# Scores of the heads of 16: keys laid out by array half, pairs of 64-row matmuls, and a rotary exchange in quarters

**Profile.** The page is one execution under the profiler, slowest core; times in us unless marked ns, Lnnn a source line. Parts: engine busy times, 40 slices in busy tenths (PEclk is TensorE's granted clock), DMA queues, the critical chain, the costliest instruction groups (busy, mean ns, idle before and its releaser), DMA issues. The chain is left out here.

```text
span 3896.6 us, 38628 instructions
## 1 busy us (share of the span) xinstructions
PE 3756.3 (96%) x14392; PEld 2118.2 (54%) x14392; DVE 2031.0 (52%) x3331; ACT 951.7 (24%) x1946; POOL 938.7 (24%) x844
## 2 busy tenths in 40 slices
PE   7998999999999999999999889999999999999998
PEld 5665555555555555544444566666566655444443
DVE  6875332232232222333444668745544356999995
ACT  3443322222222222211101144423222222000000
POOL 4444433333333333300000245411011110000000
PEclk9999999999999999999999999999999999999999
DMA  4000000000000000100000100010100000111101
GB/s 172 28 1 11 28 1 28 28 1 27 1 28 27 1 27 1 28 19 11 11 22 11 48 1 12 1 48 1 32 11 26 6 2 10 33 37 39 33 27 43
DMA packets 83542, 89.63 MB, mean 23 GB/s; under 512 B 28304, under 2 KB 59408, under 8 KB 82720
## 3 DMA queue, kind: packets, MB, share of 16 engines
q1 hardware_dynamic: 83360, 87.16, 7.3%
HBM read 82.96 MB, written 4.19 MB: 22 GB/s over the span
## 5 line engine op out<-in xcount | busy, mean ns | idle before, releaser
L1364 PE MATMUL pp<-HT,W 128*128 128x512 f32 (+2 forms) x3904 | 1331.3, 494 | 29.7 <-DMA HT<-x_T 13.9
L1364 PEld LDWEIGHTS pp<-HT,W 128*128 128x128 f32 (+1 forms) x3904 | 633.7, 191 | 626.3 <-issue 608.7
L1364 PE MATMUL ou<-W,OT 128*128 128x512 f32 x1920 | 852.0, 595 | 10.4 <-DVE X L1279 9.7
L1364 PEld LDWEIGHTS ou<-W,OT 128*128 128x128 f32 x1920 | 355.1, 190 | 436.6 <-issue 399.9
L902 POOL TENSOR_TENSOR E<-E,small 128x512 f32<-128x512 f32 x256 | 264.4, 1054 | 1146.9 <-DVE small L1262 1146.9
L1279 DVE TENSOR_TENSOR X<-X,ou 128x512 f32<-128x512 f32 x448 | 303.4, 681 | 432.7 <-PE ou L1364 432.1
L874 POOL TENSOR_TENSOR SW<-SW,AUX 128x512 f32<-128x512 f32 x160 | 203.4, 1271 | 556.1 <-ACT SW L933 556.0
L1190 DVE TENSOR_TENSOR QT<-pp,AUX 128x512 f32<-128x512 f32 x128 | 88.5, 692 | 429.8 <-ACT SW L933 429.8
L941 ACT ACTIVATE E<-E 128x512 f32<-128x512 f32 x256 | 161.3, 630 | 593.3 <-DVE E L1252 351.9
L932 ACT ACTIVATE SW<-pp 64x512 f32<-64x512 f32 x224 | 122.6, 548 | 727.6 <-PE pp L1364 726.5
L1364 PEld LDWEIGHTS pp<-W,HT 128*128 128x128 f32 x2304 | 267.4, 192 | 17.0 <-issue 15.8
(11 more groups left out here) (103 smaller groups left out, 3878.1 us busy)
## 6 DMA issues: line engine op xcount, KB each, us to landing
W<-cross_q SPq DMA_DIRECT2D x8, 1024.0 KB, 5.6
W<-cross_o SPq DMA_DIRECT2D x8, 1024.0 KB, 8.6
HT<-x_T SPq DMA_DIRECT2D x4, 1024.0 KB, 11.7
X<-x_tok SPq DMA_DIRECT2D x4, 1024.0 KB, 15.8
HT<-ctx_T SPq DMA_DIRECT2D x4, 1024.0 KB, 16.0
HT<-ctx_T SPq DMA_DIRECT2D x16, 256.0 KB, 4.8
out<-X SPq DMA_DIRECT2D x4, 1024.0 KB, 4.3
W<-w1T SPq DMA_DIRECT2D x7, 512.0 KB, 4.0
```

The source lines that it names most:

```text
L1364: ins = pe.matmul(ps, lhsT, rhs, start=i == 0, stop=i == len(pairs) - 1)
```

**Old kernel.**

| what | value |
|---|---|
| measured time, median of 3 (lowest to highest) | 3896.3 us (3895.36 to 3899.04) |
| span of the profiled execution | 3896.6 us |
| PE busy | 3756.3 us (96%) |
| DVE busy | 2031.0 us |
| ACT busy | 951.7 us |
| POOL busy | 938.7 us |
| first and last start of the score matmuls of 16-channel heads (line 1428), two stages together | 30.4 and 2536.0 us |
| PE and DVE busy in 2400 to 2500 us, in the second of these stages | 94.34 and 80.55 us |

**Reference program.**

```python
q = (x @ Wq).reshape(B, S, 32, 16); k = (x @ Wk).reshape(B, S, 8, 16); v = (x @ Wv).reshape(B, S, 8, 16)
q, k = rope(q), rope(k)            # rope(t) = t*cos + concat(-t[..., 8:], t[..., :8])*sin
scores = einsum("bkgqd,bksd->bkgqs", q, k) / 4     # 4 query heads share a key head
attn = softmax(where(causal, scores, -inf))
out = einsum("bkgqs,bksd->bkgqd", attn, v) @ Wo
x = layernorm(x + out)             # then cross-attention and a feed-forward block, the same way
```

**Modification.** The partitions of queries and keys are ordered anew: four key heads on the lower 64 partitions and four on the upper 64, and in each half 32 partitions of first channels before 32 of second channels. `Kbd` has 256 columns, since each half of the array holds its own four heads. A unit's scores are four matmuls with 64 rows and 256 columns, alternating between the lower and the upper rows and between the two banks; both banks are reported full after the second pair. The rotary exchange is four copies of 32 partitions in place of two of 64, with as many columns as before. The copy of the turned probabilities writes the same 512 columns in another order. The weights are permuted and the constants built to match.

```diff
-        own_head = part(8)
+        own_head = part(4)
...
-                pool.tensor_tensor(Kbd[:, r % 2, :].rearrange("p (g k) -> p g k", g=8),
-                                   KT[:, b * SEQ:(b + 1) * SEQ].unsqueeze(1).to_broadcast([P, 8, SEQ]),
-                                   own_head.unsqueeze(2).to_broadcast([P, 8, SEQ]),
+                pool.tensor_tensor(Kbd[:, r % 2, 0:256].rearrange("p (g k) -> p g k", g=4),
+                                   KT[:, b * SEQ:(b + 1) * SEQ].unsqueeze(1).to_broadcast([P, 4, SEQ]),
+                                   own_head.unsqueeze(2).to_broadcast([P, 4, SEQ]),
                                    ALU.mult).then_inc(s_kbd, 1)
...
+            def swap_quarters(r, u, n):
+
+                if r >= 2:
+                    act.wait_ge(s_rope, r - 1)
+                for at, of in ((0, 32), (32, 0), (64, 96), (96, 64)):
+                    ins = act.activation(SW[at:at + 32, r % 2, 0:n], bank("pp", u)[of:of + 32, 0:n], ACT.Copy)
+                return ins
...
-                    swap_halves(st.rope, st.q, 512).then_inc(by_act["pp"], 1)
+                    swap_quarters(st.rope, st.q, 512).then_inc(by_act["pp"], 1)
                     act.wait_ge(full["pp"], st.kv.n + 1)
-                    swap_halves(st.rope + 1, st.kv, P)
+                    swap_quarters(st.rope + 1, st.kv, P)
...
+                        elif unit.task.kind == HD16:
+                            dst = PT[:, unit.n % 2, i * 512:(i + 1) * 512].rearrange("p (b h q) -> p h b q", b=2, h=2)
+                            src = bank("tr", u)[:, :].rearrange("p (h b q) -> p h b q", h=2, b=2)
...
+                    if task.kind == HD16:
+                        pe.wait_ge(s_kbd, unit.kbd + 1)
+                        ps = [take("sc", u) for u in st.sc]
+                        for i in range(2):
+                            for t in range(2):
+                                rows = slice(64 * t, 64 * t + 64)
+                                ins = pe.matmul(ps[t][:, 256 * i:256 * i + 256], QT[rows, unit.i, 2 * i:2 * i + 2, :],
+                                                Kbd[rows, unit.kbd % 2, 0:256], start=True, stop=True)
+                                if i:
+                                    ins.then_inc(full["sc"], 1)
+                        continue
                     for i, u in enumerate(st.sc):
                         ps = take("sc", u)
-                        if task.kind == HD16:
-                            pe.wait_ge(s_kbd, unit.kbd + 1)
-                            b = unit.i
-                            ins = pe.matmul(ps[:, :], QT[:, b, 2 * i:2 * i + 2, :],
-                                            Kbd[:, unit.kbd % 2, :], start=True, stop=True)
```

More of the change, by code:

```diff
@@ L1422, in _ @@
                         pe.wait_ge(s_rope, unit.rope_done)
+                    if task.kind == HD16:
[9 more added lines that the diff above has]
+                        continue
                     for i, u in enumerate(st.sc):
                         ps = take("sc", u)
-                        if task.kind == HD16:
-                            pe.wait_ge(s_kbd, unit.kbd + 1)
-                            b = unit.i
-                            ins = pe.matmul(ps[:, :], QT[:, b, 2 * i:2 * i + 2, :],
-                                            Kbd[:, unit.kbd % 2, :], start=True, stop=True)
-                        elif task.kind == CROSS0:
+                        if task.kind == CROSS0:
                             for b in range(GB):
@@ L1584, in constants @@
     c["causal"] = np.where(np.arange(SEQ)[None, :] > (p % SEQ)[:, None], np.float32(FUTURE), np.float32(0))
-    c["own_head"] = (((p % 64) // 8)[:, None] == np.arange(8)[None, :]).astype(np.float32)
+    c["own_head"] = (((p % 32) // 8)[:, None] == np.arange(4)[None, :]).astype(np.float32)
     c["iota"] = (p[:, None] + P * np.arange(4)[None, :]).astype(np.float32)
@@ L1593, in constants @@
     cos, sin = tables(SEQ, 16)
-    sign = np.where(p < 64, -1, 1).astype(np.float32)
+    sign = np.where(p % 64 < 32, -1, 1).astype(np.float32)
     c["rope16"] = np.stack([cos.T[p % 8], sin.T[p % 8] * sign[:, None]], 1).astype(np.float32)
@@ L1620, in by_half @@
     def by_half(w, heads):
-        w = w.reshape(DIM, 8, heads // 8, 2, 8)
-        return w.transpose(0, 2, 3, 1, 4).reshape(DIM, heads * 16)
+        w = w.reshape(DIM, 2, 4, heads // 8, 2, 8)
+        return w.transpose(0, 3, 1, 4, 2, 5).reshape(DIM, heads * 16)
     def out_rows(w):
```

**Forecast.** The prediction took TensorE to bound the kernel, busy 94.7 of 100 us. It kept 0.8 of the 42 us saved on scores: 3896.3 - 42 x 0.8 = 3863 us, range 3848 to 3880 us.

**Outcome.** The edit cost 1.3% of the run time.

The changed kernel takes 3946.15 us (median; 3946.07 to 3946.25), beside 3896.56 us for the kernel before in the same comparison: a ratio of 1.0129, 95% interval 1.0115 to 1.0143. It is 50 us slower, where 33 us faster was forecast. The profiled execution spans 3944.4 us.

The account below looks back on a forecast made before the run.

Parts of the forecast that it names:

- TensorE bounds the kernel where the change acts.: Mid first stage with heads of 16: TensorE taken as the limit, busy 94.7 of 100 us, VectorE 78.6, ScalarE 44.8.
- The 42 us from the scores: Score matmuls on TensorE: 1.07 us instead of 1.72, so 0.65 us saved per unit, 64 units in two stages.
- Most of this is off the path: ScalarE's added copies, 55 us, claimed mostly harmless: ScalarE under half busy, an AQ step's result wanted some three units later.
- a fifth of the gain lost: VectorE's waits for ScalarE's exchange copies: a fifth of the 42 us expected lost there, VectorE some 85% busy.
- The size of the added work: Rotary exchange on ScalarE: two more copies of 593 ns and two of 273 ns per AQ step, 55 us in all.
- The 1 or 2 us that the prediction saw at the start of the stages: Start of the stages: first scores wait for the rotary exchange, claimed to lose 1 or 2 us.
- The slower side named in the prediction: AQ steps: longer copies hold VectorE and the softmax, 55 us on the path against 42 saved, about 3909 us; slower 0.04.
- The forecast had said so for 32: ScalarE's exchange copies: a copy of 32 partitions should last no less than 64 partitions (593 ns) or 128 (579 ns).

**Why the prediction was wrong.**

The main cause: the rotary exchange in four copies instead of two adds 1.7 us to ScalarE's queue in each of 32 projection steps, and TensorE waits behind that queue. With the four copies alone the kernel took 3933.95 us beside 3894.85 before, 39 of the 50 us. With the new scores (the pairs of 64-row matmuls) and the old two copies, which bring the wrong channels together, it took 3896.08 us: the gain from the scores was nothing. Both together cost 50 us. That the sum is 12 us more than the copies alone lies mostly in TensorE's clock, as the traces read: on top of the four copies the pairs took 15 us off TensorE's busy time in place of 25, at a mean granted clock of 0.91 and 0.92 in the two stages, where the copies alone had 0.95.

**"TensorE bounds the kernel where the change acts."** This step failed first. It was read from a busy share of 94.7%. With ScalarE's copy of the turned probabilities moved ahead of the next unit's exponentials, and nothing else changed, the kernel before took 3855.54 us beside 3896.06: every second unit had been waiting for a chain through VectorE and ScalarE. The chain runs from the scores through the softmax head, the exponentials and the copy to the product with the values, and lasts about 6.5 us. TensorE's own work in that stretch was nearly as long (its wait was 0.27 or 0.66 us), so its busy share hid the chain, and shorter scores mostly uncovered it.

On this the Trainium skill, "Perfetto Trace Analysis", section "Identifying the Most-Contended Engine", says to optimize the engine with the highest occupancy first, and warns that TensorE's matmul busy share is not a good measure of how near a kernel is to its roofline. The warning fits this case, where the step was read from that share: 0.65 us less work for TensorE in 64 units saved nothing here, while 1.7 us more in 32 steps for ScalarE, busy 45 of 100 us, cost 39 us.

**The 42 us from the scores.** The duration was right: from the scores to the transposes 1.07 us instead of 1.72. Its worth was wrong. With the old two copies, 0.5 us came off the units with a projection (9.68 to 9.18) and nothing off the units with an output product (8.28 to 8.69 before, 8.48 with the pairs); other units, the first two of the first stage above all (19.5 us for 17.4), lost it again. Even with the turned probabilities copied first the pairs saved only 3 us (3852.55 for 3855.54), because there VectorE is next: in the unit behind a finished layernorm the time rose from 11.29 to 13.69 us, which took back most of what the other units of that round had gained.

**"Most of this is off the path", a fifth of the gain lost.** The size of the added work was right, 587 and 268 ns a copy. Its place was misjudged: the result of a projection step is wanted three units later, but its copies stand in the queues of today. Three consumers behind them are urgent: VectorE's softmax of the next unit, which stands behind the rotary step; the turned probabilities, which stand behind that softmax's exponentials; and the layernorm's turned tiles, which stand behind the exchange itself. Moving VectorE's and POOL's rotary work behind the next softmax gave back 32 us (3914.5 for 3946.15). With all four copies but the turned probabilities copied first the kernel took 3882.74 us, still 30 us more than with two copies in that order, and the unit that turns layernormed tiles was 3.1 us longer in it. The 1 or 2 us that the prediction saw at the start of the stages are not in its sum; the first scores start 1.5 us later (31.9 for 30.4).

The slower side named in the prediction, all 55 us on the path against 42 saved, was the right road with two wrong amounts: 39 came onto the path by themselves, and nothing was saved.

**The clock.** It was left out. In the changed kernel the granted clock was 0.55 for 3.8 us behind a wait of 2.73 us, and the matmuls with the values took 3.68 us for 1.89; behind a wait of 0.97 us in the kernel with the pairs and two copies they took 1.99 us. The Trainium skill, "TensorE: Matmul & The Clock Gate", section "HAM oscillation — how this bites in real kernels", says that waits between groups of matmuls can throw the engine back to its lower clock, so that the cost of the slow start is paid behind each of them instead of once. This trace agrees where the clock fell: the 2.73 us wait was followed by 1.8 us of slower matmuls. But it did not fall behind every such wait: behind 2.49 us at 244 us in the kernel before it stayed at 1.00.

**What to carry to other kernels.**

Before work is taken off the busiest engine, follow one of its short waits back through the queues of the others: a few tenths of a microsecond of idle time at the same place in every second unit, as the kernel before had (0.27 or 0.66 us), can mean that a chain of other engines already sets the pace. Work whose result is wanted late still delays all that stands behind it in the same in-order queue, so look at what follows it there, not at when it is needed. And count a ScalarE copy by its columns: the copies here, cut along partitions, were done twice at full price (587 ns for 32 partitions, 593 for 64).

**What was not expected of the hardware.**

A copy out of PSUM on ScalarE took the same time for 32, 64 and 128 partitions of 512 columns: 587, 593 and 579 ns. The forecast had said so for 32; that it holds down to a quarter of the partitions is now measured. A wait of under 3 us can take TensorE's clock down, and need not: in the changed kernel 2.73 us of idle time was followed by a granted clock of 0.55, and in the kernel before two waits of 2.49 us for the same product were followed by 1.00 (244 to 246 us) and 0.62 (322 to 326 us). Behind 0.97 us, with the pairs and the old two copies, it stayed at 1.00 (262 to 264 us). So the length of the one wait did not decide it. A single reorder on ScalarE, with no work removed, was worth 40 us in a kernel whose TensorE was busy 96% of its span.
